# Attention's inverse of the running sum by Ln and Exp on ScalarE with a Newton step, v*k on VectorE, and the output bias as a product

## What was changed

The reciprocal on VectorE is replaced: ScalarE computes near = exp(-ln(sum)), and VectorE forms short = -sum*near, nearly = vk*near and ratio = (short + 2)*nearly, which is v*k times the inverse with one Newton step; attention is then ratio*qf. VectorE forms vk = (v + bv)*kf straight from PSUM, so ScalarE no longer copies v, and GpSimd no longer does v*k, q*(v*k) and the residual with the bias. The output bias enters as a product of a row of ones with the bias, accumulated in PSUM ahead of the output product. A table of ScalarE that holds both functions is loaded behind the tanh. Small constants (seven lines of VectorE) move from behind the attention to before the moments. The turned x, the queries and the output product use other PSUM banks, and the 17 + 2 + 3 products of ones around the attention become 5. The core of the diff (allocations, semaphores and moved lines are left out):

```diff
-    WARM, WARM_START = 17, 7
+    WARM, WARM_START = 5, 7
...
-            def v_times_k(h):
-                s = slice(h * W, (h + 1) * W)
-                pool.wait_ge(v_done, h + 1)
-                pool.wait_ge(kf_done, h + 1)
-                pool.tensor_tensor(vk[:, s], v[:, s], kf[:, s], ALU.mult).then_inc(vk_done, 1)
-
-            def residual_base(h):
-
-                ts = slice(h * TH, (h + 1) * TH)
-                pool.tensor_tensor(xb[:, ts, :], x_sb[:, ts, :], gated_bc[:].unsqueeze(1).broadcast_to([P, TH, D]),
-                                   ALU.add).then_inc(xb_done, 1)
-
-            v_times_k(0)
-            pool.wait_ge(tg_done, 1)
-            pool.tensor_scalar(gated_bc[:], bc_sb, tg[:, 0:1], None, ALU.mult).then_inc(gated_bc_done, 1)
-            pool.wait_ge(gated_bc_done, 1)
-            residual_base(0)
-            v_times_k(1)
-
-            s = slice(0, W)
-            pool.wait_ge(vk_done, 1)
-            pool.wait_ge(qf0_done, 1)
-            pool.tensor_tensor(vqk[:, s], vk[:, s], qf[:, s], ALU.mult).then_inc(vqk0_done, 1)
-            residual_base(1)
-
-
-            pool.wait_ge(xb_done, NH)
+
+            pool.wait_ge(rstd_done, NH)
...
             def copy_xnt(h):
                 act.wait_ge(xnT_ps, h + 1)
-                act.activation(xnT[:, h * W:(h + 1) * W], ps[4 * h + 1][:], ACT.Copy).then_inc(xnT_done, 1)
-
-            def value(h):
-                act.wait_ge(v_ps, h + 1)
-                act.activation(v[:, h * W:(h + 1) * W], ps[4 * h + 1][:], ACT.Identity, bias=bv_sb).then_inc(v_done, 1)
-
+                act.activation(xnT[:, h * W:(h + 1) * W], ps[4 * h + 3][:], ACT.Copy).then_inc(xnT_done, 1)
+
+
+            def near_inverse(h):
+                s = slice(h * W, (h + 1) * W)
+                act.wait_ge(sum_ps, h + 1)
+                act.activation(lnsum[:, s], ps[4 * h][:], ACT.Ln).then_inc(lnsum_done, 1)
+                act.wait_ge(lnsum_done, h + 1)
+                act.activation(near[:, s], lnsum[:, s], ACT.Exp, scale=-1.0).then_inc(near_done, 1)
 
             act.wait_ge(kq_in, 16)
             act.activation(tg[:], g_sb, ACT.Tanh).then_inc(tg_done, 1)
+            act.preload_act_table_set("natural_log_exp_and_others")
             copy_ct(0)
             elu_parts(0, k_ps, ps[2], kexp, krelu, bk_sb, k_act)
             copy_ct(1)
-            act.wait_ge(vcr_in, 16)
-            value(0)
+            act.wait_ge(wrc_ps, 1)
+            act.wait_ge(b1T_ps, 1)
+            act.activation(wr_centred[:], ps[7][:, 0:E], ACT.Copy).then_inc(wrc_done, 1)
+            act.activation(b1T[:], ps[7][0:B1_ROWS, P:2 * P], ACT.Copy).then_inc(b1T_done, 1)
             elu_parts(1, k_ps, ps[6], kexp, krelu, bk_sb, k_act)
-            act.wait_ge(wrc_ps, 1)
-            act.activation(wr_centred[:], ps[7][:, 0:E], ACT.Copy).then_inc(wrc_done, 1)
-            act.wait_ge(b1T_ps, 1)
-            act.activation(b1T[:], ps[7][0:B1_ROWS, P:2 * P], ACT.Copy).then_inc(b1T_done, 1)
             copy_xnt(0)
-            value(1)
+            near_inverse(0)
+            s = slice(0, W)
+            act.wait_ge(q_ps, 1)
+            act.activation(qexp[:, s], ps[2][:], ACT.Exp, bias=bq_sb).then_inc(q_act, 1)
             copy_xnt(1)
-            elu_parts(0, q_ps, ps[3], qexp, qrelu, bq_sb, q_act)
-            elu_parts(1, q_ps, ps[7], qexp, qrelu, bq_sb, q_act)
+            act.activation(qrelu[:, s], ps[2][:], ACT.Relu, bias=bq_sb).then_inc(q_act, 1)
+            near_inverse(1)
+            elu_parts(1, q_ps, ps[6], qexp, qrelu, bq_sb, q_act)
...
-            def inverse(h):
-
-                dve.wait_ge(sum_ps, h + 1)
-                dve.reciprocal(inv[:, h * W:(h + 1) * W], ps[4 * h][:]).then_inc(inv_done, 1)
-
-            elu_sum(kf, kexp, krelu, 0, k_act, kf_done)
-            normalise(0)
-            normalise(1)
-            elu_sum(kf, kexp, krelu, 1, k_act, kf_done)
-            inverse(0)
-            elu_sum(qf, qexp, qrelu, 0, q_act, qf0_done)
-            inverse(1)
-
-            def attend(h, ready):
-
-                s = slice(h * W, (h + 1) * W)
-                dve.wait_ge(inv_done, h + 1)
-                dve.wait_ge(ready, 1)
-                dve.tensor_tensor(attn[:, s], vqk[:, s], inv[:, s], ALU.mult).then_inc(attn_done, 1)
-
-            attend(0, vqk0_done)
-
-            s = slice(W, T)
-            elu_sum(qf, qexp, qrelu, 1, q_act, qf1_done)
-            dve.wait_ge(qf1_done, 1)
-            dve.wait_ge(vk_done, NH)
-            dve.tensor_tensor(vqk[:, s], vk[:, s], qf[:, s], ALU.mult).then_inc(vqk1_done, 1)
...
+            dve.memset(ones_row[:], 1.0).then_inc(ones_made, 1)
             dve.wait_ge(iotas_made, 9)
             dve.tensor_scalar(b2_row_in[:], b2_row[:], 31, None, ALU.bitwise_and).then_inc(b2_row_done, 1)
             dve.tensor_scalar(b1_row_of[:], b2_row[0:B1_ROWS, :], 2, None, ALU.logical_shift_right).then_inc(b1_row_done, 1)
...
+            def value_key(h):
+
+                s = slice(h * W, (h + 1) * W)
+                dve.wait_ge(v_ps, h + 1)
+                dve.wait_ge(kf_done, h + 1)
+                dve.scalar_tensor_tensor(vk[:, s], ps[4 * h + 1][:], bv_sb, kf[:, s], ALU.add, ALU.mult).then_inc(vk_done, 1)
+
+
+            def key_share(h):
+                s = slice(h * W, (h + 1) * W)
+                dve.wait_ge(near_done, h + 1)
+                dve.scalar_tensor_tensor(short[:, s], ps[4 * h][:], -1.0, near[:, s], ALU.mult, ALU.mult).then_inc(short_done, 1)
+                dve.wait_ge(vk_done, h + 1)
+                dve.tensor_tensor(nearly[:, s], vk[:, s], near[:, s], ALU.mult).then_inc(nearly_done, 1)
+                dve.wait_ge(short_done, h + 1)
+                dve.wait_ge(nearly_done, h + 1)
+                dve.scalar_tensor_tensor(ratio[:, s], short[:, s], 2.0, nearly[:, s], ALU.add, ALU.mult).then_inc(ratio_done, 1)
+
+            def attend(h):
+
+                s = slice(h * W, (h + 1) * W)
+                dve.wait_ge(ratio_done, h + 1)
+                dve.wait_ge(qf_done, h + 1)
+                dve.tensor_tensor(attn[:, s], ratio[:, s], qf[:, s], ALU.mult).then_inc(attn_done, 1)
+
+            elu_sum(kf, kexp, krelu, 0, k_act, kf_done)
+            normalise(0)
+            normalise(1)
+            value_key(0)
+            elu_sum(kf, kexp, krelu, 1, k_act, kf_done)
+            value_key(1)
+            key_share(0)
+            elu_sum(qf, qexp, qrelu, 0, q_act, qf_done)
+            attend(0)
+            key_share(1)
+
             def add_attention(h):
 
                 ts = slice(h * TH, (h + 1) * TH)
                 dve.wait_ge(y_ps, h + 1)
-                dve.wait_ge(xb_done, h + 1)
-                dve.scalar_tensor_tensor(x1[:, ts, :], ps[4 * h + 2][:].rearrange("p (t d) -> p t d", d=D), tg[:, 0:1],
-                                         xb[:, ts, :], ALU.mult, ALU.add).then_inc(x1_done, 1)
+                dve.wait_ge(tg_done, 1)
+                dve.scalar_tensor_tensor(x1[:, ts, :], ps[4 * h + 3][:].rearrange("p (t d) -> p t d", d=D), tg[:, 0:1],
+                                         x_sb[:, ts, :], ALU.mult, ALU.add).then_inc(x1_done, 1)
...
             add_attention(0)
-            attend(1, vqk1_done)
+            elu_sum(qf, qexp, qrelu, 1, q_act, qf_done)
+            attend(1)
...
             def turn_xn(h):
 
-                pe.wait_ge(v_done, h + 1)
                 pe.wait_ge(xn_done, h + 1)
                 for t in range(TH):
-                    mm = turn(ps[4 * h + 1][:, t * P:(t + 1) * P], xn[:, h * TH + t, :])
+                    mm = turn(ps[4 * h + 3][:, t * P:(t + 1) * P], xn[:, h * TH + t, :])
                 mm.then_inc(xnT_ps, 1)
 
             def keys(h):
...
 
             def queries(h):
                 pe.wait_ge(xnT_done, h + 1)
-                pe.matmul(ps[4 * h + 3][:], wq_sb, xnT[:, h * W:(h + 1) * W], start=True, stop=True).then_inc(q_ps, 1)
+                pe.matmul(ps[4 * h + 2][:], wq_sb, xnT[:, h * W:(h + 1) * W], start=True, stop=True).then_inc(q_ps, 1)
...
             turn_xn(0)
             values(1)
             queries(0)
+            pe.wait_ge(wrc_done, 1)
+            pe.wait_ge(b1T_done, 1)
             turn_xn(1)
             sums(1)
-            pe.wait_ge(wrc_done, 1)
-            pe.wait_ge(b1T_done, 1)
             queries(1)
-            pe.wait_ge(q_act, 2 * NH)
-            keep_warm(WARM, 7)
-            pe.wait_ge(inv_done, NH)
-            keep_warm(2, 7)
+
+            def bias_rows(h):
+                for j in range(2):
+                    pe.matmul(ps[4 * h + 3][j * HALF:(j + 1) * HALF, :].rearrange("p (t d) -> p t d", d=D), ones_row[:],
+                              bc_sb[0:1, :].unsqueeze(1).broadcast_to([1, TH, D]), start=True, stop=False)
 
             def attended(h):
 
...
                 for t in range(TH):
                     for j in range(2):
                         at = (h * TH + t) * P + j * HALF
```

(58 more changed lines are left out.)

## The computation

```python
q = elu(layernorm(x) @ wq + bq) + 1          # 1024 tokens x 128
k = elu(ctx @ wk + bk) + 1
v = ctx @ wv + bv
k_cumsum = cumsum(k over the 16 heads)       # heads of 8 features
x = x + tanh(g_xattn) * ((q * (k / k_cumsum) * v) @ wc + bc)
h = layernorm(x)
expert = argmax(softmax(h @ Wr))             # 8 experts, one for each token
x = x + tanh(g_ffn) * p_max * (gelu(h @ W1[expert] + b1) @ W2[expert] + b2)
```

## Where the time went without the edit

| | us |
|---|---|
| median of 3 runs | 78.78 (78.09 to 80.70) |
| the profiled execution | 79.04 |
| its span in the profile | 77.2 |
| busy PE / DVE / ACT / POOL | 63.8 / 42.6 / 33.9 / 32.9 |
| chain that ended last | PE 48%, DVE 28%, issue 7%, DMA 5%, ACT 4% |

### Its profile

How to read it: one execution, slowest core, us unless ns; L and a number is a source line. 1 busy time by engine, 2 the same in 40 slices (tenths; PEclk the granted TensorE clock), 3 DMA queues, 4 the chain that set the end, 5 groups by cost and what they waited for, 6 DMA issues and landing times.

```text
span 77.2 us, 2153 instructions
## 1 busy us (share of the span) xinstructions
PE 63.8 (83%) x760; PEld 46.2 (60%) x760; DVE 42.6 (55%) x164; ACT 33.9 (44%) x94; POOL 32.9 (43%) x52
## 2 busy tenths in 40 slices
PE   4978999839996869768999799998999999998300
PEld 1234453404352745238867698997999999997200
DVE  5316999999999996799702253442425223211100
ACT  3323887770000338960133443456546665555000
POOL 6203799606994236005686850000000455555720
PEclk9999999999999999996599999999999999999998
DMA  0899999900000440446975999999899831121110
GB/s 5 232 309 308 295 290 290 328 34 0 0 0 4 136 139 5 135 137 256 263 220 119 337 326 346 347 349 283 265 297 320 303 124 36 34 66 45 34 34 0
DMA packets 13402, 13.61 MB, mean 176 GB/s; under 512 B 952, under 2 KB 9424, under 8 KB 13392
## 3 DMA queue, kind: packets, MB, share of 16 engines
q1 hardware_dynamic: 12608, 11.77, 49.9%
q0 software_dynamic: 640, 1.57, 7.1%
q10 hardware_dynamic: 144, 0.13, 0.9%
HBM read 8.49 MB, written 1.57 MB: 130 GB/s over the span
## 4 chain that ended last, share of the span: by engine, by line
PE 48%; DVE 28%; issue 7%; DMA 5%; ACT 4%; DVEq 2%; POOL 1%; ACTq 0%
PE ps L947 16%; PE ps L971 13%; DVE inv L520 6%; DMA c_sb<-in_ctx_dram 5%; PE ps L910 4%; DVE xn L507 4%; PE ps L769 3%; DVE kf L515 3%; DVEq L240 2%; DVE x L560 2%; PE ps L764 2%; PE ps L928 2%; PE ps L901 2%; DVE qf L515 2%; DVE sxT L715 2%
## 5 line engine op out<-in xcount | busy, mean ns | idle before, releaser
L461 ACT ACTIVATE hid<-ps,pair_b 128x128 f32<-128x128 f32 x60 | 17.2, 368 | 14.7 <-PE ps L947 14.7
L376 POOL DMA_INDIRECT out_dram<-acc,order x8 | 7.8, 975 | 20.3 <-DVE acc L733 20.3
L769 PE MATMUL ps<-ones 128*128 128x512 bf16 x49 | 13.6, 416 | 2.4 <-ACT qrelu L395 1.4
L947 PE MATMUL ps<-pair_sxT,w_sb 128*64 128x128 f32 x208 | 13.9, 276 | 1.0 <-DVE pair_sxT L722 0.9
L971 PE MATMUL ps<-w_sb,hid 128*64 128x128 f32 x208 | 13.6, 272 | 0.0
L733 DVE SCALAR_TENSOR_TENSOR acc<-ps,share,acc 128x128 f32 (+1 forms) x15 | 5.3, 351 | 14.8 <-PE ps L971 12.6
L947 PEld LDWEIGHTS ps<-pair_sxT,w_sb 128*64 128x64 f32 x208 | 11.4, 137 | 2.3 <-DVE pair_sxT L722 2.1
L971 PEld LDWEIGHTS ps<-w_sb,hid 128*64 128x64 f32 x208 | 11.2, 137 | 0.0
L370 POOL DMA_INDIRECT acc<-x_rows,order x8 | 7.9, 988 | 7.3 <-DMA x_rows<-xn 5.2
L769 PEld LDWEIGHTS ps<-ones 128*128 128x128 bf16 x49 | 4.5, 104 | 8.3 <-ACT qrelu L395 2.2
L520 DVE RECIPROCAL inv<-ps 128x512 f32<-128x512 f32 x2 | 6.7, 3341 | 0.0
(11 more groups left out here) (146 smaller groups left out, 100.5 us busy)
## 6 DMA issues: line engine op xcount, KB each, us to landing
w_sb<-in_w_dram SPq DMA_DIRECT2D x15, 256.0 KB, 4.0
w_sb<-w_all SPq DMA_DIRECT2D x13, 256.0 KB, 4.2
w_all<-in_w_dram SPq DMA_DIRECT2D x4, 512.0 KB, 7.3
c_sb<-in_ctx_dram SPq DMA_DIRECT2D x2, 256.0 KB, 4.3
x_sb<-in_x_dram SPq DMA_DIRECT2D x2, 256.0 KB, 4.6
x_rows<-x SPq DMA_DIRECT2D x2, 256.0 KB, 3.3
x_rows<-xn SPq DMA_DIRECT2D x2, 256.0 KB, 2.3
vcr_sb<-in_vcr_params_dram SPq DMA_DIRECT2D x1, 212.5 KB, 5.0
```

The costliest lines, as they stand in the source:

```text
L376: pool.indirect_dma_start(out=out_rows, out_offset=bass.IndirectOffsetOnAxis(ap=order[:, b:b + 1].bitcast(U32), axis=0), in_=acc[:, b, 0:D ...
L461: last = act.activation(hid[:, i % HIDS, c, :], ps[i % HRING][:, c * P:(c + 1) * P], ACT.Gelu, bias=pair_b1[:, i, c:c + 1])
L769: pe.matmul(ps[bank][:].rearrange("p (t s) -> p t s", s=P), ones[:], ones[:].unsqueeze(1).broadcast_to([P, TH, P]), start=True, stop=True)
L947: mm = pe.matmul(ps[i % HRING][j * HALF:(j + 1) * HALF, c * P:(c + 1) * P], w1_sb[:, i, c * P + j * HALF:c * P + (j + 1) * HALF], rows, st ...
```

## Expected

VectorE's order in the attention stage was taken as the bound, its second attention product ending at 21.7 instead of 25.15 us and everything behind moving along: 78.8 - 3.4 = 75.4 us, range 74.0 to 77.3.

## On the chip

Change in run time: -5.0%.

The changed kernel takes 74.95 us (74.30 to 75.96) against 78.62 us (78.09 to 80.70) for the kernel before, each the median of 4 runs; the ratio is 0.950, with a 95% interval of 0.942 to 0.958. The span of the profiled execution falls from 77.2 to 72.4 us, its own time from 79.04 to 74.63 us.

A forecast was written before the change was run, and what follows sets the result against it.

The forecast's parts named there:

- The forward schedule: Attention stage, from the second kexp at 10.32 us: second half's attention product ends at 21.7 against 25.15 us, 3.4 us earlier.
- the added term for hand-overs: Attention stage: 0.3 us added to the schedule's 21.4 us, giving 21.7 us for the second half's attention product.
- GpSimd's share: Attention stage: with GpSimd gone, the normalisation and kf should end a microsecond or two sooner.
- What was said to move with the chain: Behind the attention: everything, weights' transfers included, is released by VectorE's chain and should move with it, 3.4 us earlier.
- The two ways to the other side: ScalarE reloading its table at each Ln and Exp, or a lower TensorE clock; slower overall was given 0.04.
- the microsecond named: TensorE: a lower clock after fewer keep-warm products, costing a microsecond or so; no chance of its own given.
- the way with four loads: ScalarE: functions share no table, four loads of 1.28 us cost 5.1 us, giving 80.5 us; no chance of its own given.

## Afterwards

### Why the prediction was right, and which step was too small

The forecast was 75.4 us (74.0 to 77.3), faster; measured were 74.95 us against 78.62 us, a ratio of 0.950 (0.942 to 0.958). Of the closeness some is chance: the median fell by 3.67 us and the profiled execution by 4.41 us, while the times of one kernel lay up to 2.6 us apart.

**The main cause.** VectorE's chain from the first kf to the second half's attention product shrank by 4.10 us, from 16.54 to 12.44 us in the profiled executions, and routing behind it took 9.31 and 9.32 us, so it moved forward whole. It took two parts together: the reciprocals' removal and GpSimd's leaving. With the reciprocal alone put back into the changed kernel the stretch was 16.83 us; with GpSimd alone kept busy beside the changed kernel, on results that nothing reads, it was 15.95 us; with the inverse alone changed in the kernel before it was 16.54 us, nothing won. Against the kernel before, the inverse without GpSimd's leaving gives 0 to 0.8 us of the stretch (16.54 us with the inverse alone changed; 15.95 us and, with the clock held up, 15.70 us in the changed kernel with GpSimd kept busy, where v*k is already on VectorE), GpSimd's leaving without the inverse gives none (16.83 us), and both give 4.10 us. The 0.5 us of constants moved to the front, the bias as a product and the value copy that ScalarE no longer makes belong to the second part of this pair; they weren't run apart. The copy may count: with the inverse alone changed VectorE waited 1.10 us for ScalarE.

**Why they need each other.** The kernel before, start us and us, the eight normalisations and GpSimd's later work:

```profile
9.22 3.19 DVE L507 TENSOR_SCALAR xn<-x_sb,mv 128x128 f32<-128x128 f32 x8
...
14.25 1.27 POOL L324 TENSOR_TENSOR vk<-v,kf 128x512 f32<-128x512 f32 x1 [0.69 <-DVE kf L515]
...
18.07 1.26 POOL L342 TENSOR_TENSOR vqk<-vk,qf 128x512 f32<-128x512 f32 x1 [2.55 <-DVE qf L515]
...
19.29 1.27 POOL L329 TENSOR_TENSOR xb<-x_sb,gated_bc 128x512 f32<-128x512 f32 x1
```

A reciprocal, which reads PSUM, took 3.34 us (from 17.84 us on) with GpSimd at work for most of it, and 3.35 us in the changed kernel with the reciprocal put back, where GpSimd worked for 0.4 us of the second one. So the second half's v*k, q*(v*k) and the second residual base cost nothing in the kernel before; it was GpSimd's first-half work that held VectorE, at the normalisations (3.19 against 2.13 us) and the second kf (1.77 against 0.68 us). Once the reciprocal is gone, VectorE runs short products on SBUF, and GpSimd's work holds them: the attention product took 1.78 us beside it and 0.73 us without, eight normalisations 4.14 and 2.13 us, while the product named short, which reads PSUM, kept 0.68 us. The Trainium skill, page "SBUF — State Buffer", section "Who interferes with whom", says that a VectorE instruction with two SBUF inputs contends with a GpSimd instruction that reads SBUF, and one with at most one SBUF input outside the 2-port modes doesn't; these rows agree with it. The same section lists `tensor_scalar`, the normalisation's operation, among those that can enter 2-port modes and so can contend; the 4.14 us beside 2.13 us agree. The other way round, with GpSimd gone and the reciprocal kept, VectorE forms two vk and two ratio products of about 0.7 us where it formed one product before: by an estimate from these rows 2.2 us more, as much as the free normalisations and kf give back (1.06 + 1.09 us).

**The forward schedule**, laid out from the second kexp on, was right nearly row by row: the first near inverse at 13.7 us forecast, 13.46 measured; first attention product 17.2, measured 17.13; ratio of the second half 19.3, measured 19.13; second attention product 21.7, measured 21.19. It was laid out from an event that the change hardly moved (the second kexp at 10.32 us before and 10.42 us after), engine by engine with durations of rows. Of the last 0.5 us, about half is the added term for hand-overs, 0.3 us, which wasn't needed (products that don't wait for the one before overlap it by 0.06 to 0.08 us, which pays for the waits between the others); the other half was there at the first near inverse, with Ln and Exp at 0.59 and 0.63 us instead of 0.69 and overlaps on ScalarE.

**The step that was mis-sized** is GpSimd's share: normalisation and kf "a microsecond or two sooner". The second kf did end 1.4 us sooner, but with GpSimd kept busy in the changed kernel the stage was 3.5 us longer, since later products are held as well (the first attention product by 1.05 us, the second half's product vk*near by 0.5 us). The schedule had these at full speed without saying that this was worth nearly as much as the reciprocal's own removal (4.4 us with it put back); so the sum was right while the reasons gave the reciprocal too much of it.

**What was said to move with the chain** did: routing to 0.01 us, and the first transfer of experts' weights behind it was issued at 29.99 instead of 33.94 us. The span shrank by another 0.85 us behind the order of the tokens, which nothing here explains and which lies within what this part varies by.

**The two ways to the other side** are real, though neither happened. The joint table's load ran from 3.57 to 4.85 us, ahead of the first copy at 5.47 us; with the explicit load left out, four loads of 1.28 us appeared and the kernel took 84.91 us. The Trainium skill, page "ScalarE: Activation LUTs", section "Table sets: the hidden batching unit", counts one load for ln followed by exp, as one set has both; the measurement decides: with only automatic loads this kernel loaded a table ahead of each of them, and one load served all only when it was put there by name. Fewer products of ones cost nothing here: TensorE waited only 0.30 us ahead of the first output product, and its clock stayed full through the attention and until 30.3 us. With the reciprocal back it waited 2.43 us, the granted clock went to 0.50, and routing took 10.97 us; 14 more products of ones brought it back to 9.31 us. With GpSimd kept busy the same thing cost 3.2 us, and with the four table loads 5.1 us. So the clock's price was 1.7 to 5.1 us in such schedules, more than the microsecond named, and the way with four loads came out 4.4 us above the 80.5 us named for it mainly by the clock.

### What to carry to other kernels

Ask of a slow operation what runs beside it for free: removing two reciprocals of 3.35 us paid 0 to 0.8 us until the work that GpSimd hid behind them, and that held VectorE's short SBUF products, was taken away too. Lay the new schedule out forward from the first event that the change doesn't touch, engine by engine, with durations of rows. Where two functions of ScalarE alternate, see in the trace that one load serves both, and where filler products are dropped, see that TensorE's idle stretch stays short.

### What the runs showed of the hardware

- An idle stretch of TensorE of 2.28 to 2.49 us, in four kernels, was followed by a granted clock of 0.50; the kernel before had 1.36 us idle ahead of its filler products and kept 1.00. At 0.50 sixteen output products took 1.97 instead of 1.09 us. The routing stretch, an alternation of VectorE and TensorE, took 9.31 or 9.32 us in the five kernels whose clock was full at its start, and 10.97, 12.54 and 14.38 us where the clock was low over its first 3, 5 and 12 us or so.
- GpSimd is held by VectorE as well: its 96x128 subtraction took 0.42 us in the kernel before, where it began first (21.00 us, VectorE's product at 21.11 us), and 0.75 us in the changed one, where it began (15.84 us) while VectorE's qf (15.52 to 16.30 us) was running.
- Switching ScalarE's table cost 1.31 us in all (copy's end 12.66 us, Ln's start 13.97 us), little over the 1.28 us of the load's row.
